# Six graph stages on one core: end-row gathers started inside the edge sweep, node programs written out

**Trace summary.** One profiled execution on the slowest core, in us unless ns is written; L12 is line 12 of the kernel. 1 busy time (PEld: TensorE's weight loads), 2 busy tenths in 40 slices (PEclk: granted clock), 3 DMA queues, 4 the chain that ended last, 5 costly groups with the idle time before them and its releaser, 6 DMA issues. The chain is left out here.

```text
span 6311.9 us, 97173 instructions
## 1 busy us (share of the span) xinstructions
PE 3619.4 (57%) x19907; PEld 2804.4 (44%) x19907; DVE 2502.4 (40%) x4073; ACT 1391.5 (22%) x3059; POOL 3912.0 (62%) x3936
## 2 busy tenths in 40 slices
PE   1369888896588887266666661333333443333334
PEld 1346555564366665266665651233233323323322
DVE  4323333334455555256666665222222222222224
ACT  0112222222133332023322321111111111111111
POOL 2467777776300004667777765777777667777775
PEclk9689999988799998578877875555555565555556
DMA  9579999994366663456655642444444344444442
GB/s 339 182 231 294 294 286 289 296 285 137 108 225 224 223 223 120 99 157 183 182 167 172 180 144 72 126 127 126 125 127 126 106 106 126 126 126 126 126 125 73
DMA packets 760796, 1090.21 MB, mean 173 GB/s; under 512 B 128353, under 2 KB 441638, under 8 KB 757366
## 3 DMA queue, kind: packets, MB, share of 16 engines
q1 hardware_dynamic: 318660, 393.02, 20.1%
q0 software_dynamic: 135456, 306.11, 19.5%
q10 hardware_dynamic: 306588, 390.09, 18.4%
HBM read 662.62 MB, written 427.19 MB: 173 GB/s over the span
## 5 line engine op out<-in xcount | busy, mean ns | idle before, releaser
L1053 POOL DMA_INDIRECT gath<-sender_table,idx x1664 | 1657.2, 996 | 544.8 <-issue 426.7
L1260 DVE TENSOR_TENSOR_SCAN scan<-meta,scan,bank 128x512 f32<-128x512 bf16 x624 | 798.6, 1280 | 2064.6 <-DVEq L1257 2064.3
L1129 PE MATMUL bank<-ident,gath 128*128 128x128 f32 x1664 | 464.0, 434 | 1367.2 <-DMA gath<-sender_table,idx 1367.2
L1472 POOL DMA_INDIRECT gath<-attention_table,idx x832 | 875.2, 1052 | 271.7 <-issue 202.0
L1053 POOL DMA_INDIRECT gath<-joint_table,idx x832 | 853.6, 1026 | 280.5 <-issue 212.3
L1129 PEld LDWEIGHTS bank<-ident,gath 128*128 128x128 f32 x1664 | 297.7, 217 | 1533.3 <-DMA gath<-sender_table,idx 1533.3
L1197 ACT ACTIVATE rows<-bank 128x512 f32<-128x512 f32 x624 | 372.6, 597 | 1216.6 <-ACTq L1196 1168.8
L1155 PE MATMUL bank<-ident,scan 128*128 128x128 f32 x2496 | 569.3, 373 | 4.9 <-PEq L1153 4.9
L695 POOL COPY idx<-end_i 128x4 int32<-128x4 int32 (+1 forms) x65 | 13.5, 208 | 857.7 <-POOLq L694 857.4
L1155 PEld LDWEIGHTS bank<-ident,scan 128*128 128x128 f32 x2496 | 471.1, 202 | 131.2 <-issue 131.2
L1136 PE MATMUL bank<-ident,gath 128*128 128x128 f32 x1664 | 377.3, 312 | 0.0
(11 more groups left out here) (245 smaller groups left out, 6037.8 us busy)
## 6 DMA issues: line engine op xcount, KB each, us to landing
recv<-receiver_rows SPq DMA_DIRECT2D x624, 256.0 KB
scan_rows<-rows ACTq DMA_DIRECT2D x624, 256.0 KB
attention_scan_rows<-rows ACTq DMA_DIRECT2D x208, 264.0 KB
receiver_rows<-gath ACTq DMA_DIRECT2D x26, 2048.0 KB, 11.1
meta<-edge_meta SPq DMA_DIRECT2D x208, 256.0 KB
factor_rows<-gath ACTq DMA_DIRECT2D x208, 256.0 KB
gath<-factor_rows SPq DMA_DIRECT2D x208, 256.0 KB
scan_rows<-rows SPq DMA_DIRECT2D x208, 256.0 KB
```

The lines of the kernel that those rows point to most:

```text
L1053: pool.indirect_dma_start(out=landed[s][:, c, 0:width], out_offset=None, in_=table[:, :], in_offset=bass.IndirectOffsetOnAxis(ap=idx[s][:, ...
L1129: ins = pe.transpose(b[:, c * P:(c + 1) * P], g[:, c, 0:F], ident[:, :])
L1260: chain(v.tensor_tensor_scan(scan[s % 2][:, :], go_on, src, scan[1 - s % 2][:, EB - 1:EB], ALU.add if k == 1 else ALU.mult, ALU.max if k = ...
L1472: pool.indirect_dma_start(out=gath[s][:, c, :], out_offset=None, in_=att_d[:, :], in_offset=bass.IndirectOffsetOnAxis(ap=idx[s][:, c:c + 1 ...
```

**Timings so far.**

- time, median of 3 (lowest to highest): 6326.05 us (6321.72 to 6329.73)
- the profiled execution's own time; its span: 6313.65 us; 6311.9 us
- mean granted TensorE clock: 0.721
- busy: PE, DVE, ACT, POOL: 57%, 40%, 22%, 62%
- DMA: 1090.21 MB, mean 173 GB/s

**Task.**

```python
# layer 0: message network, maximum over the edges of a receiver
msg = relu(concat([h[src], h[dst], w[:, None]], 1) @ W1 + b1) @ W2 + b2
agg = segment_max(msg, dst, n)
x1  = layernorm(x + relu(concat([x, agg], 1) @ U1 + c1) @ U2 + c2)
# layer 1: sum of relu(concat([x_i, x_j]) @ Wm + bm), then a dense update
agg = segment_sum(relu(concat([variables[senders], factors[receivers]], -1) @ Wm + bm), senders, n)
h   = relu(concat([variables, agg], -1) @ Wc + bc);   x2 = layernorm(x1 + variables + h)
# layer 2: attention with 4 heads, softmax over the edges of a receiver
out = segment_sum(alpha[..., None] * Wh[:, src, :], dst, n);   x3 = layernorm(x2 + out)
# layer 3: two mean aggregations with dense products
h = relu(x @ W_in[0] + mean(x[src], dst) @ W_in[1])
h = h @ W_out[0] + mean(h[src], dst) @ W_out[1];   x4 = layernorm(x3 + h)
```

**Modification.** Each phase now returns five programs, one for each engine, and the sweep and the node phase of a stage are put into one section, so an engine passes from one to the other by itself. ScalarE counts each block that has been stored in `e_kept`; GpSimd, right after its sweep gathers, waits for the count that a few groups of end rows need (`need_i`, from the row starts) and gathers them into 8, 12 or 13 buffers. Indices are read straight from `end_i` and `start_i`, with no copy. The node programs are written out (`straight`, no loop), with tile counts from `GROUP_TILES`, so the 3 empty tiles are skipped; the output is stored group by group. At the start of the stores of stage 0 and of stage 2 the last 16 and 32 blocks of the two scan tables are filled with zeros in pieces of 128 words. The relation sweep (stage 2) also takes over the loads of `bar_c`, `first_c` and `last_bar` from the start of attention, on ScalarE's queue.

```diff
+NR = -(-N // P)
+CLEARED = (0, 16, 32)
+GROUP_TILES = [min(CT, NR - g * CT) for g in range(NG)]
...
+def straight(n, unroll, *pieces):
+    for i in range(n + max(lag for lag, _ in pieces)):
+        for lag, f in pieces:
+            if 0 <= i - lag < n:
+                f((i - lag) // unroll, (i - lag) % unroll)
...
+                    chain(v.tensor_scalar(need_f[:, 0:NG - 1], start_f[0:1, CT:NT:CT], 1.0, float(EB - 1), ALU.max, ALU.add))
+                    chain(v.tensor_copy(need_i[0][:, 0:NG - 1], need_f[:, 0:NG - 1]))
+                    chain(v.tensor_scalar(need_i[0][:, 0:NG - 1], need_i[0][:, 0:NG - 1], EB.bit_length() - 1, None, ALU.logical_shift_right))
+                    for j in (1, 2):
+                        chain(v.tensor_scalar(need_i[j][:, 0:NG - 1], need_i[0][:, 0:NG - 1], NB - CLEARED[j], None, ALU.max))
...
+            ring = {1: list(range(8, 16)), 3: list(range(NG))}.get(k, list(range(4, 16)))
+            checked = (3, 7, 11) if k == 2 else (3, 7) if k == 3 else (3,)
+            need = need_i[{1: 1, 3: 2}.get(k, 0)]
...
-                    def gather(q, s):
-                        pool.wait_ge(n_gath_free, 1)
-                        pool.sem_inc(n_gath_free, -1)
-                        pool.tensor_copy(idx[s][:, :], end_i[:, part(q, s, 2, CT)]).then_inc(n_idx, 1)
-                        pool.wait_ge(n_idx, 1)
-                        pool.sem_inc(n_idx, -1)
-                        for c in range(CT):
-                            pool.indirect_dma_start(out=gath[s][:, c, 0:width], out_offset=None, in_=from_d[:, :],
-                                                    in_offset=bass.IndirectOffsetOnAxis(ap=idx[s][:, c:c + 1], axis=0),
-                                                    bounds_check=last_row, oob_is_err=False).then_inc(node_got[s], 16)
+                def gather(q, s):
+                    g = 2 * q + s
+                    if g == 0 or g - 1 in checked:
+                        upto = min([c for c in checked if c >= g], default=NG - 1)
+                        pool.wait_ge(e_kept, pool.value_load(need[0:1, upto:upto + 1], min_val=1, max_val=NB) if upto < NG - 1 else NB)
+                        pool.sem_inc(n_rows_kept, 1)
+                    if k == 3:
+                        pool.wait_ge(t_gath_free, 1)
+                        pool.sem_inc(t_gath_free, -1)
+                    elif g >= len(ring):
+                        pool.wait_ge(n_gath_free, 1)
+                        pool.sem_inc(n_gath_free, -1)
+                    for c in range(GROUP_TILES[g]):
+                        t = g * CT + c
+                        pool.indirect_dma_start(out=gath[ring[g % len(ring)]][:, c, 0:width], out_offset=None, in_=from_d[:, :],
+                                                in_offset=bass.IndirectOffsetOnAxis(ap=end_i[:, t:t + 1], axis=0),
+                                                bounds_check=last_row, oob_is_err=False).then_inc(node_got[g], 16)
...
-                    work = [(8 if gathers else 0, scatter)] * makes_recv + [(0, gather)] * gathers
-                    if work:
-                        steps(pool, NG, 2, *work)
+                work = [(0, gather)] * gathers + [(8 if gathers else 0, scatter)] * makes_recv
+                if work:
+                    straight(NG, 2, *work)
...
+                def store_out(q, s):
+                    g = 2 * q + s
+                    sp.wait_ge(n_tab, 1)
+                    sp.sem_inc(n_tab, -1)
+                    whole = min(CT, N // P - g * CT)
+                    if whole:
+                        sp.dma_start(out[g * EB:g * EB + whole * P, :].rearrange("(t p) f -> p t f", p=P), x_nm[:, g * CT:g * CT + whole, :]).then_inc(out_done, 16)
+                    if whole < CT and N % P:
+                        sp.dma_start(out[N - N % P:N, :], x_nm[0:N % P, N // P, :]).then_inc(out_done, 16)
...
+                if k == 0:
+                    sp.dma_start(scan_d[EP - CLEARED[1] * EB:EP, :].rearrange("(p r) f -> p r f", p=P),
+                                 zero_c[:, :].unsqueeze(1).to_broadcast([P, CLEARED[1] * CT, F])).then_inc(cleared, 16)
+                if k == 2:
+                    flat = att_scan_d[EP - CLEARED[2] * EB:EP, :].rearrange("(p r) f -> p (r f)", p=P)
+                    sp.dma_start(flat.rearrange("p (r f) -> p r f", f=P), zero_c[:, :].unsqueeze(1).to_broadcast([P, CLEARED[2] * CT * (F + HEADS) // P, P])).then_inc(cleared, 16)
+                if work:
+                    straight(NG, 2, *work)
...
                         act.wait_ge(stored[s], 16)
                         act.sem_inc(stored[s], -16)
+                        act.sem_inc(e_kept, 1)
...
+        def run(*programs):
+            with nc.Block() as block:
+                @block.gpsimd
+                def _(pool):
+                    for gpsimd, sync, tensor, scalar, vector in programs:
+                        gpsimd(pool)
...
-        node_phase(0)
+        run(node_phase(0))
...
-            node_phase(k)
+            run(sweep, node_phase(k))
```

More of the change, by code:

```diff
@@ new lines, in tiles, with nodes, gpsimd @@
+            def tiles(q, s):
+                lo = (2 * q + s) * CT
+                return slice(lo, lo + GROUP_TILES[2 * q + s])
+            def nodes(q, s):
+                return slice(tiles(q, s).start * P, tiles(q, s).stop * P)
+            def gpsimd(pool):
+                last_row = pool.to_reg(EP - 1)
+                def gather(q, s):
[8 more added lines that the diff above has]
+                    elif g >= len(ring):
@@ L703, in scatter @@
[L703 to L714, removed]
@@ new lines, in scalar, with chain, keep_aggT, hidden @@
+            def scalar(act):
+                def chain(ins):
+                    ins.then_inc(a_done, 1)
+                    act.wait_ge(a_done, 1)
+                    act.sem_inc(a_done, -1)
+                def keep_aggT(q, s):
+                    n = GROUP_TILES[2 * q + s] * P
+                    act.wait_ge(n_agg_turned, 1)
+                    act.sem_inc(n_agg_turned, -1)
+                    act.sem_inc(n_agg_free, 1)
+                    act.activation(aggT[s][:, 0:n], agg_ps[s][:, 0:n], ACT.Copy).then_inc(n_aggT, 1)
+                def hidden(q, s):
+                    n = GROUP_TILES[2 * q + s] * P
+                    act.wait_ge(n_hid_ps, 1)
+                    act.sem_inc(n_hid_ps, -1)
+                    if k == 5:
+                        chain(act.activation(hid[s][:, 0:n], hid_ps[:, 0:n], ACT.Copy))
+                    elif k == 4:
+                        chain(act.activation(hid[s][:, 0:n], hid_ps[:, 0:n], ACT.Relu))
+                        chain(act.activation(xT[:, nodes(q, s)], hid_ps[:, 0:n], ACT.Relu))
+                    else:
+                        chain(act.activation(hid[s][:, 0:n], hid_ps[:, 0:n], ACT.Relu, bias=(c1 if k == 1 else bc)[:, 0:1]))
+                    act.sem_inc(n_hid, 1)
+                def deviation(q, s):
+                    w = GROUP_TILES[2 * q + s]
+                    act.wait_ge(n_var, w)
+                    act.sem_inc(n_var, -w)
+                    act.activation(std[s][:, 0:w], mv[s][:, 0:w, 1], ACT.Sqrt, bias=eps[:, 0:1]).then_inc(n_std, 1)
+                def turned_x(q, s):
+                    n = GROUP_TILES[2 * q + s] * P
+                    act.wait_ge(n_x_turned_a, 1)
+                    act.sem_inc(n_x_turned_a, -1)
+                    chain(act.activation(xT_new[s][:, 0:n], x_ps[:, 0:n], ACT.Copy))
+                    act.sem_inc(n_x_bank_free, 1)
+                    act.sem_inc(n_x_turned_v, 1)
+                    if by_matmul:
+                        act.sem_inc(n_xT_new, 1)
+                def table(q, s):
+                    w = GROUP_TILES[2 * q + s]
+                    if q > 0:
+                        act.wait_ge(n_stored[s], 16)
+                        act.sem_inc(n_stored[s], -16)
+                    act.wait_ge(n_tab_ps, 1)
+                    act.sem_inc(n_tab_ps, -1)
+                    chain(act.activation(rows[s][:, 0:w, 0:F], tab_ps[:, 0:w * F].rearrange("p (t f) -> p t f", f=F), ACT.Copy))
+                    act.sem_inc(n_bank_free[7], 1)
+                    act.sem_inc(n_heads if k == 2 else n_tab, 1)
+                work = ([(new + 2, table)] * (w_tab is not None) + [(new + 1, turned_x)] * turn + [(late, deviation)] * norm
+                        + [(1, hidden), (0, keep_aggT)] * dense)
+                straight(NG, 2, *work)
+                if w_tab is not None:
+                    for s in range(2):
+                        act.wait_ge(n_stored[s], 16)
+                        act.sem_inc(n_stored[s], -16)
@@ L1016, in node_phase @@
                 started["scatter"] += 1
+            return gpsimd, sync, tensor, scalar, vector
         def edge_phase(k):
             expands = k <= 2
-            table, width = (joint_d, 2 * F) if k == 1 else (send_d, F)
+            table, width = (joint_d[0:NR * P, :], 2 * F) if k == 1 else (send_d, F)
```

(253 more changed lines are left out.)

1302 lines of the change are left out of this document (531 added, 771 removed).

**Estimate beforehand.** GpSimd's gathers were taken to set the pace in the sweeps of stages 1, 4 and 5, with VectorE becoming stage 5's limit. Gains 30 + 28 + 22 + 30 + 13 + 15 - 10 = 128 us gave 6198 us, range 6135 to 6250.

**After the run.** The edit saved 2.6% of the run time.

The changed kernel took 6155.27 us (median of 8, 6145.96 to 6167.75) beside 6320.08 us for the kernel before: ratio 0.974, 95% interval 0.9729 to 0.9751. That is 165 us less, where 128 were forecast; the time lies inside the stated range. The profiled execution has a span of 6144.3 us, 167.6 less than before.

What follows compares the result with a forecast made beforehand.

Steps and rivals of the forecast that it cites:

- The sum of 128 us: Whole kernel: 30 + 28 + 22 + 30 + 13 + 15 - 10 = 128 us gained, giving 6198 us.
- Five terms for the stages: Gains forecast by stage: stage 1 22 us, stage 2 30, stage 3 13, stage 4 30, stage 5 28.
- GpSimd sits idle between its last sender rows and the first end rows, and then sets the pace in stage 4: Stage 4: without 12.39 us idle, 49 gathers take 64 us; the last comes 24 to 34 us earlier, 30 us gained.
- In stage 5 VectorE becomes the limit, 28 us: Stage 5: VectorE needs 5.26 us a group; 12 x 0.6 us, about 10 us earlier start, grouped output: 28 us.
- The loads moved out of attention's start gain 15 us: Start of attention: moving its small loads elsewhere gains 15 us.
- The fills of zeros hold the table stores, 10 us lost in stage 0: Stages 0 and 2: fills ahead of table stores last about 31 and 64 us, partly hidden; stage 0 loses 10 us.
- The price of 0.061 us a packet: Fills of zeros: 0.061 us a packet puts 16896 and 8192 packets on 16 engines at about 64 and 31 us.
- 0.75 us a group: Node phases: dropping GpSimd's index copies saves 0.75 us in each group.
- The way to a slower end: Fills hold every store and written-out programs stall engines, 6 x 13 x 2 us: about 6360 us; slower given 0.03.
- Stages 1 to 3: Gains forecast for the first three sweep stages: 22 us in stage 1, 30 in stage 2, 13 in stage 3.
- the estimate of 8: Stage 1: scatters share GpSimd and VectorE takes about 8 us a group; 22 us gained.
- hide wholly under the sweep: Stage 2: end-row gathers fit wholly under a sweep that leaves GpSimd idle; 30 us gained.

**Why the prediction was right, and which of its terms were off.**

**The main cause.** The change made the kernel 165 us faster because it shortens the stretch between the last scan of a sweep (VectorE's last step over its edges) and the next stage, five times: 698.1 us together before, 549.7 after in the profiled executions. It has three main parts. Starting to gather the end rows (the scanned rows that hold each node's aggregate) inside the sweep is worth about 67 us: with sweep and node phase in two sections again, everything else kept, the kernel took 6218.7 us, and each of the five stretches was 7 to 17 us longer, 66.7 together. Writing the node programs out and reading indices in place gave the kernel before 53 us when done alone (6262.9 instead of 6315.7 us), 35.6 of them in these stretches. Leaving the empty tiles out is worth 20 to 30 us: with them back the changed kernel took 6175.9 us, its span grew from 6144.3 to 6174.6 us and the stretches by 31.3. A fourth part is read from the traces and was not tried by itself: the output stored by groups ends 3.1 us after the last group instead of 14.4, 11 us. In the five stretches these parts make 66.7 + 35.6 + 31.3 + 11.3 = 144.9 of 148.4 us; as they were measured on different kernels, they need not add up so closely.

**The sum of 128 us: right in its range, and partly by luck.** Five terms for the stages, 123 us, are the mechanism that was forecast, and they gave 148.4. The other two, 15 us gained by moved loads and 10 us lost to fills of zeros, both failed, and by chance nearly cancel.

**"GpSimd sits idle between its last sender rows and the first end rows, and then sets the pace in stage 4": right.** The prediction had the last end row gathered 24 to 34 us earlier and 30 us gained. The last gather now ends 57.0 us after the last scan instead of 82.6, the first end row follows 0.30 us behind the last sender row instead of 13.4, and the stage became 28.2 us shorter (1187.6 to 1159.4). The prediction put all of it down to the wait, the index copies and three gathers fewer. Undone one at a time, the early start is worth 13.2 us there and the empty tiles 10.5, 4 of them in the gathers and 6 in the work behind the last one. The last group, shorter by three tiles, was left out of the prediction's sum in every stage.

**"In stage 5 VectorE becomes the limit, 28 us": right in kind, 34 measured.** VectorE's groups there follow each other after 5.6 us on the mean instead of 6.1; the prediction had 5.26. 13.7 us depend on the early start, 11 are the output, and written-out programs (5.8 us when done alone) and the empty tiles (2.0) make most of the rest.

**"The loads moved out of attention's start gain 15 us": wrong; they gain nothing.** These are nine small loads of edge marks for attention, and the change issues them a stage earlier, on ScalarE's queue. Put back, they left the time as it was (ratio to the kernel before 0.9736 beside 0.974): attention became 23.0 us longer and the stage before it 25.5 shorter. At attention's start they blocked SyncE's queue: the first load behind them took 39.48 us to issue. At the start of stage 2, where the change put them, the copies that the sweep waits for took 20.6 us instead of 5.9, and were issued 12.6 us later. The step missed what the loads would collide with at their new place. Nor is it the price of all nine: by the packets, eight of them, in pieces of 256 bytes, were down in 9 us, and one, 6.5 KB in 3328 pieces of 2 bytes, took 33 us. The Trainium skill, page "DMA: Bandwidth & Descriptors", section "Specifications", asks for at least 512 B in a transfer for line rate; this trace agrees: 179 GB/s with the pieces of 256 bytes, at a DMA share of 96.7%, and 290 GB/s with the fills' pieces of 512 bytes.

**"The fills of zeros hold the table stores, 10 us lost in stage 0": a store was held, but the stage lost nothing.** The change fills the ends of two scan tables with zeros, in SyncE's queue ahead of the table stores. Stage 0 ended 8.7 us earlier than before, though its first table store, behind the smaller fill, took 7.22 us to issue; before and after:

```profile
240.46 0.42 SPq L728 DMA_DIRECT2D joint_table<-rows  x1
```

```profile
235.15 0.63 SPq L786 DMA_DIRECT2D scan_rows<-zero_c  x1
241.54 7.22 SPq L765 DMA_DIRECT2D joint_table<-rows  x1
```

What ends that stage are GpSimd's scatters of receiver rows, which had the same index copies as the gathers. They began 0.7 us later and lasted 66.6 us instead of 75.7; in the kernel before with written-out programs alone they lasted 67.9. That gain was in no term of the prediction. The changed kernel's DMA issues and rate (GB/s in 40 slices of 2 us from 2394) and SyncE's rows at the end of stage 2's sweep:

```profile
attention_scan_rows<-zero_c SPq DMA_DIRECT2D x1, 8448.0 KB, 32.7
GB/s 136 227 235 313 305 326 309 294 291 291 289 290 292 292 291 290 289 105 0 231 105 33 64 83 216 101 66 33 215 150 66 33 102 241 79 53 33 195 174 66
...
2397.00 0.65 SPq L790 DMA_DIRECT2D attention_scan_rows<-zero_c  x1
2431.47 0.39 SPq L765 DMA_DIRECT2D attention_table<-rows  x1
```

The larger fill was down in 32.7 us, not 64, and the first table store, issued 34.5 us after it, did not have to wait for it. The price of 0.061 us a packet was a mean over packets of 1.3 KB; 16896 packets in 32.7 us on 16 engines are 0.031 us each. The smaller fill took 17.3 us instead of 31. No run leaves the fills out, so what they cost in all stays open.

**The written-out programs were priced by GpSimd's index copies alone, 0.75 us a group.** For 13 groups of gathers that is 9.75 us. Done alone, the edit took 8.3 us off stage 4's gathers (76.3 to 68.0) and 7.0 off the stretch, and 5.8 off stage 5's, where the sum has 12 x 0.6 us. The 5.8 us that it gave before stage 1 were left out. How much of its 53 us is the loops and how much the copies was not tried. The way to a slower end, in which the fills hold every store and written-out programs stall the engines at each group, did not come about: this run was faster, and behind the fill of stage 0 only four stores took over 1 us to issue.

**Stages 1 to 3** were forecast at 22, 30 and 13 us and gave 28.2, 36.9 and 21.7 between sweep and next stage. In stage 1 VectorE's groups follow after 8.5 us on the mean, close to the estimate of 8. In stage 2 the gathers do not hide wholly under the sweep, as the prediction had it: 32 of 49 were issued before the last scan ended, the last 76 us behind it. Nor are the eight to thirteen buffers the reason for the gain: with two in stages 1, 2, 4 and 5 only 8 of stage 2's gathers came before the last scan, that stretch grew by 4.7 us and the kernel took 6159.4 us.

**Left open.** The scans of stage 2's sweep lasted 728.9 us in the kernel before and 715.6 to 718.6 in all six others, also in the one whose sweep code was that of before. No run tells why. Some 10 us of what written-out programs gave lie there, and in the same run attention's scans lasted 7.9 us longer than before.

**What to carry to other kernels.**

Where an engine that feeds the next phase goes idle as a phase drains, let it start on what has already been stored, with a counter in place of a barrier; two buffers were nearly as good here as a dozen. Look at the end of each phase as a chain: leaving out three empty tiles, which makes the last group short, was worth 20 to 30 us here, and stores by groups some 11 more by the traces. A load in small pieces moved to another queue keeps its price if the new place is also the start of a phase; it should land where nothing waits for the DMA engines, and its pieces should be counted first: here 6.5 KB cost more than 1.7 MB.

**What was not expected of the hardware.**

A load of 128 KB on SyncE took 39.48 us to issue with nine loads in small pieces ahead of it in its queue, and 0.34 us without them: an issuing engine can be held by its own queue. Of the nine it was the smallest that lasted longest: 6.5 KB in 3328 pieces of 2 bytes took 33 to 40 us, 1.7 MB in 6656 pieces of 256 bytes 9 us. The store that took 7.22 us behind a fill instead of 0.42 shows the same. Pieces of 512 bytes from one tile of zeros were written at 290 GB/s, about as fast as stage 1's sweep moves its own, 1.2 KB on the mean (294 GB/s in the fourth and fifth slices of the page before).
